# Direct making of all powers of the poles, and a weight that multiplies the inputs

**Profiler page.** How to read it: one execution, slowest core, us unless ns; L and a number is a source line. 1 busy time by engine, 2 the same in 40 slices (tenths; PEclk the granted TensorE clock), 3 DMA queues, 4 the chain that set the end, 5 groups by cost and what they waited for, 6 DMA issues and landing times.

```text
span 265.6 us, 4363 instructions; the slowest of 8 cores (261.4 to 265.6 us)
## 1 busy us (share of the span) xinstructions
PE 201.8 (76%) x1526; PEld 176.8 (67%) x1526; DVE 220.5 (83%) x555; ACT 101.7 (38%) x231; POOL 126.7 (48%) x206
## 2 busy tenths in 40 slices
PE   0579940007969898931599999999799999999992
PEld 0534540007969898830488788787688999989892
DVE  5989999999999999467968888898568978597663
ACT  2094020001554848462346666766524221120100
POOL 7899999994000000105756888788704112050300
PEclk9999995555799999995558999999999999999998
DMA  4999940000000000000000000000000020100202
GB/s 107 294 321 301 325 147 0 0 0 0 2 1 2 0 4 2 0 0 0 2 0 0 4 0 1 4 1 0 2 0 0 2 80 0 65 16 0 81 0 79
DMA packets 5719, 12.27 MB, mean 46 GB/s; under 512 B 577, under 2 KB 3521, under 8 KB 5186
## 3 DMA queue, kind: packets, MB, share of 16 engines
q1 hardware_dynamic: 5698, 12.00, 14.4%
HBM read 9.90 MB, written 2.10 MB: 45 GB/s over the span
## 4 chain that ended last, share of the span: by engine, by line
PE 45%; DVE 41%; issue 6%; ACT 5%; DMA 1%; POOL 0%; DVEq 0%
DVE much_d L340 7%; DVE fine_d L343 7%; PE psum L1226 7%; PE psum L1234 7%; PE psum L1296 6%; PE psum L1298 6%; PE psum L1297 6%; PE psum L1231 2%; ACT zb L658 2%; DVE res L882 2%; PE psum L1256 1%; DVE tmp_d L307 1%; PE psum L1327 1%; DVE ex L732 1%; DVE tmp_d L306 1%
## 5 line engine op out<-in xcount | busy, mean ns | idle before, releaser
L1180 PE MATMUL psum<-much_d,fine_d 128*64 128x64 f32 x256 | 34.2, 237 | 29.6 <-DVE much_d L861 29.6
L1180 PEld LDWEIGHTS psum<-much_d,fine_d 128*64 128x64 f32 x256 | 27.6, 150 | 31.0 <-DVE much_d L861 30.7
L616 ACT ACTIVATE kt<-psum 64x256 f32<-64x256 f32 x32 | 19.3, 604 | 47.1 <-PE psum L1181 46.9
L1181 PE MATMUL psum<-much_d,fine_d 128*64 128x64 f32 x256 | 33.6, 235 | 0.0
L1296 PE MATMUL psum<-wbh,xh 128*128 128x324 f32 (+1 forms) x96 | 33.4, 348 | 0.0
L1298 PE MATMUL psum<-wbh,xl 128*128 128x324 f32 (+1 forms) x96 | 32.5, 338 | 0.0
L1297 PE MATMUL psum<-wbl,xh 128*128 128x324 f32 (+1 forms) x96 | 32.5, 338 | 0.0
L498 POOL TENSOR_TENSOR rsk<-rsk,powers 128x3 f32<-128x3 f32 (+1 forms) x2 | 1.4, 715 | 56.7 <-DVE rsk L875 56.7
L1181 PEld LDWEIGHTS psum<-much_d,fine_d 128*64 128x64 f32 x256 | 27.6, 151 | 0.0
L524 POOL TENSOR_TENSOR wbl<-wraw,wbh 128x580 fp32r<-128x580 f32 x16 | 24.8, 1552 | 0.0
L1226 PE MATMUL psum<-zb,w 128*128 128x128 f32 x128 | 20.3, 307 | 3.2 <-ACT zb L658 3.2
(11 more groups left out here) (253 smaller groups left out, 546.0 us busy)
## 6 DMA issues: line engine op xcount, KB each, us to landing
wraw<-wcat_t SPq DMA_DIRECT2D x4, 1160.0 KB, 15.0
w<-w_t SPq DMA_DIRECT2D x2, 1024.0 KB
out<-h SPq DMA_DIRECT2D x8, 162.0 KB, 3.8
out<-h SPq DMA_DIRECT2D x4, 188.0 KB, 2.2
winm<-win_t SPq DMA_DIRECT2D x1, 512.0 KB, 6.8
woraw<-wout_t SPq DMA_DIRECT2D x1, 512.0 KB, 14.5
lbraw<-lora_b SPq DMA_DIRECT2D x1, 512.0 KB, 14.5
bbase<-bbase_in SPq DMA_DIRECT2D x1, 512.0 KB, 14.2
```

Source lines behind the costliest of these rows:

```text
L616: ins = a(kt[half * FINE:(half + 1) * FINE, :, :, h0:h0 + GH].rearrange("p a c h -> p h a c"), psum[0:FINE, ROTATED[s % 4], :].rearrange(" ...
L1180: mm(o, fine_d[:, s % DB, 0, h], much, start=True, stop=False)
L1181: ins = mm(o, fine_d[:, s % DB, 1, h], much, start=False, stop=True)
```

**Starting point.**

- median of 3 runs: 267.27 us (267.24 to 268.15)
- profiled execution: 267.43 us, span of its slowest core 265.6 us
- spans of the 8 cores: 261.4 to 265.6 us
- busy: DVE 83%, PE 76%, PEld 67%, POOL 48%, ACT 38%
- chain that ended last: PE 45%, DVE 41%, issue 6%, ACT 5%

**Computes.**

```python
def _s4d_kernel(log_dt, C, B, inv_A_real, A_imag, L):       # C is the input x, (32, 128, 64, 2)
    dt = jnp.exp(log_dt)
    Cc = C[..., 0] + 1j * C[..., 1]
    Bc = B[..., 0] + 1j * B[..., 1]
    A = -jnp.exp(inv_A_real) + 1j * A_imag
    dtA = A * dt[:, None]
    Cc = Bc[None, :, :] * Cc
    Cc = Cc * (jnp.exp(dtA) - 1.0) / A
    ell = jnp.arange(L, dtype=jnp.float32)                  # L = 1024
    V = jnp.exp(dtA[:, :, None] * ell)
    return 2.0 * jnp.einsum('chn,hnl->chl', Cc, V).real
...
h = _s4d_kernel(...)                                        # (32, 128, 1024)
h = h + tower(layernorm(h))                                 # in-projection, 4 layers, out-projection
h = h + experts(layernorm(h))                               # base product and gated low-rank product
```

**Patch.** No power is a product of other powers any more. The 8 powers c, the 7 powers 8 b and the 15 powers 64 a are made directly: ScalarE writes the multiples of the turns and the exponentials of the multiples of the decay, VectorE takes the whole turns off, ScalarE takes sines and cosines, VectorE multiplies them by the exponentials. The weight's last part moves from GpSimd to VectorE, as a quotient that GpSimd prepares times exp(dtA)-1; it now multiplies the inputs, once for all heads, into `xw`, which the batches read in place of the inputs.

```diff
-BITS = 10
-PLACE = (0, 1, 2, 4, 5, 3, 7, 8, 10, 11)
-POWERS = 13
-ONCE, TWICE, THRICE = (slice(4 + i, 11 + i, 3) for i in range(3))
+NEAR = 8
+STEPS = (1.0, 8.0, 64.0)
...
+        xw = held(front, "xw", [P, 2, H, C])
+        tab_d = held(front, "tab_d", [P, 2, 2, H, NEAR])
...
-        def tables(eng, step, near, far, z, tmp, n_heads):
-            tt = eng.tensor_tensor
...
-        def sides(eng, much, rest, fine1, fine2, x, t, near, far):
+        def sides(eng, much, rest, fine1, fine2, t, near, far):
             tt = eng.tensor_tensor
             wide_x, wide_a = ([P, GH, COARSE, C],) * 2
             wide_p = [P, GH, 8, 8]
-            for dst, xs, part in ((much, x1s, 0), (rest, x2s, 1)):
-                yield tt(dst.rearrange("p h (a c) -> p h a c", c=C), xs[:, x, :].unsqueeze(2).broadcast_to(wide_x),
+            for dst, part in ((much, 0), (rest, 1)):
+                yield tt(dst.rearrange("p h (a c) -> p h a c", c=C), xw[:, part, t, :].unsqueeze(2).broadcast_to(wide_x),
                          far[:, part, :, t].rearrange("p a h -> p h a").unsqueeze(3).broadcast_to(wide_a), ALU.mult)
...
             pool.wait_ge(s_poles, 1)
             pool.wait_ge(s_par[1], 16)
             tt(mod, a_, a_, ALU.mult)
-            step(tt(w_re, b_, b_, ALU.mult))
-            tt(mod, mod, w_re, ALU.add).then_inc(s_mod, 1)
+            step(tt(na, b_, b_, ALU.mult))
+            tt(mod, mod, na, ALU.add)
+            tt(nu_re, par[:, B_IM], b_, ALU.mult)
+            tt(nb, par[:, B_RE], a_, ALU.mult)
+            tt(nu_im, par[:, B_RE], b_, ALU.mult)
+            step(tt(nc_, par[:, B_IM], a_, ALU.mult))
+            tt(nu_re, nu_re, nb, ALU.subtract)
+            tt(nu_im, nu_im, nc_, ALU.add).then_inc(s_numer, 1)
             for k in range(EARLY):
                 rotation(k)
...
-            pool.wait_ge(s_half, 1)
-            pool.wait_ge(s_frac, 2)
-            step(tt(one_c, sh, sh, ALU.mult))
-            step(tt(one_c, one_c, one_c, ALU.add))
-            tt(less1, em1, one_c, ALU.subtract)
...
-            tt(w_re, w_re, inv2, ALU.mult)
-            tt(w_im, w_im, inv2, ALU.mult).then_inc(s_weight, 1)
...
+            act.wait_ge(s_lam, 1)
+            act.wait_ge(s_const, 2)
+            for j in range(1, COARSE):
+                ins = a(mag_f[:, j - 1], low, ACT.Exp, scale=STEPS[2] * j)
+            ins.then_inc(s_mag, 1)
             act.wait_ge(s_turns, 1)
-            for bits in (range(6, BITS), range(6)):
-                for k in bits:
-                    ins = a(turn[:, PLACE[k]], turns, ACT.Copy, scale=float(1 << k))
-                ins.then_inc(s_turn, 1)
+            act.wait_ge(s_vecs, 16)
+            for j in range(NEAR):
+                ins = a(turn_n[:, 0, :, j], turns, ACT.Identity, bias=vec(PHASE), scale=float(j))
+            ins.then_inc(s_mult, 1)
+            act.wait_ge(s_base, 1)
+            for j in range(1, COARSE):
+                ins = a(turn_f[:, j - 1], base_t[:, 1], ACT.Copy, scale=float(j))
+            ins.then_inc(s_mult, 1)
+            for j in range(1, NEAR):
+                ins = a(turn_n[:, 1, :, j], base_t[:, 0], ACT.Copy, scale=float(j))
+            ins.then_inc(s_mult, 1)
+            for half in range(2):
+                for j in range(1, NEAR):
+                    ins = a(mag_n[:, half, :, j], low, ACT.Exp, scale=STEPS[half] * j)
+                ins.then_inc(s_mag, 1)
             a(sh, turns, ACT.Sin, scale=TWO_PI / 2)
-            a(sn, turns, ACT.Sin, scale=TWO_PI).then_inc(s_half, 1)
-            act.wait_ge(s_vecs, 16)
-            for group, bits in enumerate(GROUPS):
+            a(sn, turns, ACT.Sin, scale=vec(SIG)).then_inc(s_half, 1)
+            def trigonometry(group, turn, cosines, sines, sign):
                 act.wait_ge(s_frac, group + 1)
-                a(whole[:, bits], turn[:, bits], ACT.Abs).then_inc(s_abs, 1)
-                a(zsin[:, bits], turn[:, bits], ACT.Sin, scale=vec(SIG))
+                a(cosines, turn, ACT.Abs).then_inc(s_abs, 1)
+                a(sines, turn, ACT.Sin, scale=vec(sign))
                 act.wait_ge(s_abs, group + 1)
-                a(zcos[:, bits], whole[:, bits], ACT.Sin, bias=vec(HALF_PI), scale=-TWO_PI).then_inc(s_trig, 1)
+                a(cosines, cosines, ACT.Sin, bias=vec(HALF_PI), scale=-TWO_PI).then_inc(s_trig, 1)
+            trigonometry(0, turn_n[:, 0], tab_d[:, 1, 0], tab_d[:, 0, 0], NSIG)
+            trigonometry(1, turn_f[:], far_d[:, 0, 1:COARSE], far_d[:, 1, 1:COARSE], SIG)
+            trigonometry(2, turn_n[:, 1], tab_d[:, 0, 1], tab_d[:, 1, 1], SIG)
...
-            def decay_next(k):
-                d = decay[:, PLACE[k]]
-                return stt(decay[:, PLACE[k + 1]], d, 2.0, d, ALU.add, ALU.mult)
...
+            dve.wait_ge(s_turns, 1)
+            for i, m in enumerate(STEPS[1:]):
+                ts(base_t[:, i], turns, m, None, ALU.mult)
             step(exp_series(2, 1))
...
+            whole_turns(base_w[:], base_t[:])
             step(exp_series(3, 1))
+            tt(base_t[:], base_t[:], base_w[:], ALU.subtract).then_inc(s_base, 1)
...
             dve.wait_ge(s_const, 2)
-            for group in range(2):
+            for group, (turn, whole) in enumerate(((turn_n[:, 0], tab_d[:, 1, 0]), (turn_f[:], far_d[:, 0, 1:COARSE]),
+                                                   (turn_n[:, 1], tab_d[:, 0, 1]))):
+                dve.wait_ge(s_mult, group + 1)
+                step(whole_turns(whole, turn))
+                tt(turn, turn, whole, ALU.subtract).then_inc(s_frac, 1)
+            dve.wait_ge(s_numer, 1)
+            step(ts(inv2, mod, 0.5, None, ALU.mult))
+            step(v.reciprocal(inv2, inv2))
+            dve.wait_ge(s_vecs, 16)
+            ts(inv2s, inv2, vec(SIDE), None, ALU.mult)
+            step(tt(q_re, nu_re, inv2, ALU.mult))
+            tt(q_im, nu_im, inv2s, ALU.mult).then_inc(s_quot, 1)
+            dve.wait_ge(s_half, 1)
+            stt(one_c, sh, 2.0, sh, ALU.mult, ALU.mult).then_inc(s_one, 1)
+            dve.wait_ge(s_one, 1)
+            stt(wa, one_c, 1.0, em1, ALU.subtract, ALU.mult).then_inc(s_one, 1)
+            dve.wait_ge(s_one, 2)
+            step(tt(less1, wa, one_c, ALU.add))
+            step(stt(rot, em1, 1.0, sn, ALU.add, ALU.mult))
+            dve.wait_ge(s_quot, 1)
+            tt(wa, q_re, less1, ALU.mult)
+            tt(wb, q_im, rot, ALU.mult)
+            tt(na, q_re, rot, ALU.mult)
+            step(tt(nb, q_im, less1, ALU.mult))
+            stt(w_re, wa, -1.0, wb, ALU.mult, ALU.subtract)
+            tt(w_im, na, nb, ALU.subtract).then_inc(s_weight, 1)
+            def seeded(group, table, magnitude):
                 dve.wait_ge(s_trig, group + 1)
-                for part, turned_ in enumerate((zcos, zsin)):
-                    for dst, m in places(group, part, near=tab_d, far=far_d, z=z_d):
-                        ins = stt(dst, decay[:, m], 1.0, turned_[:, m], ALU.add, ALU.mult)
-                ins.then_inc(s_seed, 1)
-            dve.wait_ge(s_seed, 2)
-            doubled = tables(v, step, tab_d, far_d, z_d, tmp_d, H)
+                tt(table, table, magnitude.unsqueeze(1).broadcast_to(table.shape), ALU.mult).then_inc(s_seed, 1)
+            dve.wait_ge(s_mag, 3)
+            seeded(0, tab_d[:, :, 0], mag_n[:, 0])
             dve.wait_ge(s_weight, 1)
-            dve.wait_ge(s_vecs, 16)
-            ts(wtop, w_im, vec(NBOT), -1.0, ALU.mult, ALU.mult)
-            step(ts(wbot, w_re, vec(NBOT), None, ALU.mult))
-            stt(tab_d[:, 1, 0, :, 0], w_re, vec(TOP), wtop, ALU.mult, ALU.add)
-            stt(tab_d[:, 0, 0, :, 0], w_im, vec(NTOP), wbot, ALU.mult, ALU.add).then_inc(s_lin, 1)
-            dve.wait_ge(s_lin, 1)
-            for j in range(3):
-                doubled(j)
+            dve.wait_ge(s_x, 32)
+            wide_w = [x.unsqueeze(2).broadcast_to([P, H, C]) for x in (w_re, w_im)]
+            tt(xw[:, 0], x1s[:], wide_w[0], ALU.mult)
+            tt(xt[:, 0], x2s[:], wide_w[1], ALU.mult)
+            tt(xw[:, 1], x2s[:], wide_w[0], ALU.mult)
+            tt(xt[:, 1], x1s[:], wide_w[1], ALU.mult).then_inc(s_xt, 1)
+            dve.wait_ge(s_xt, 1)
+            tt(xw[:, 0], xw[:, 0], xt[:, 0], ALU.add)
+            tt(xw[:, 1], xw[:, 1], xt[:, 1], ALU.subtract).then_inc(s_xw, 1)
+            seeded(1, far_d[:, :, 1:COARSE], mag_f[:])
+            seeded(2, tab_d[:, :, 1], mag_n[:, 1])
+            dve.wait_ge(s_xw, 1)
+            dve.wait_ge(s_seed, 3)
             def batch(i):
                 wait(dve, s_kp, i - DB + 1)
                 wait(dve, s_dvm, i - DB + 1)
-                if i == 0:
-                    dve.wait_ge(s_x, 32)
-                for ins in sides(v, much_d[:, 0, u], much_d[:, 1, u], fine_d[:, u, 0], fine_d[:, u, 1], x, x, tab_d, far_d):
+                for ins in sides(v, much_d[:, 0, u], much_d[:, 1, u], fine_d[:, u, 0], fine_d[:, u, 1], x, tab_d, far_d):
```

More of the change, by code:

```diff
@@ L65 @@
 DB = 3
-GROUPS = (slice(7, POWERS), slice(0, 7))
 ROUND = 1.5 * 2.0 ** 23
@@ L78 @@
```

(89 more changed lines are left out.)

**After the run.** Change in run time: -4.3%.

| | before | after |
|---|---|---|
| median | 267.38 us (267.24 to 268.15, 4 runs) | 255.99 us (254.91 to 256.73, 4 runs) |
| profiled execution | 267.43 us | 256.73 us |
| span of its slowest core | 265.6 us | 254.9 us |
| batch 0 starts on VectorE | 55.19 us | 42.52 us |
| last sum of the 16 batches ends | 108.86 us | 97.71 us |

The ratio is 0.957, with a 95% interval of 0.955 to 0.960. The start of the batches moved by 12.67 us, their end by 11.15 us, the tower's start by 11.15 us and the end of the profiled span by 10.7 us. So the tables gained 12.7 us, the batches gave 1.5 us back, and nothing behind them changed much. The two profiled executions are read on their slowest cores; VectorE's first instruction starts at 3.04 us before and at 2.89 us after, so that 0.15 us of each shift is that of the input.

The account below looks back on a forecast made before the run. The prediction took VectorE, with its tables of powers and then 16 batches, to set the end until about 103 us. It summed 267.3 - 10.2 - 1.7 + 0.6 = 256.0 us, within 252.5 to 260.0.

Parts of the forecast that it names:

- the largest term: In the tables ahead of the batches: directly made powers leave VectorE less work, so batch 0 starts 10.2 us earlier.
- The forecast of 10.2 us for the start of the batches: VectorE's tables: three products in 10.3 us, weighted inputs about 4.5 us; batch 0 starts at 45 us instead of 55.2.
- dearer writes on ScalarE: In the tables: 29 strided writes might cost 0.1 us more each, ending the tables at 46 us, not 44; 45 taken.
- ScalarE stayed off the path: ScalarE in the tables: small instructions end near 22.5 us, all its work near 37 us, or 40 with costlier strided writes.
- The risk that was named for a slower kernel: ScalarE ahead of the sines: small instructions take 0.45 us, not 0.21, adding 14 us; kernel 270 us; chance of slower 0.03.
- The step that failed: GpSimd beside the early batches: without its weight chain its rotations end some 13 us earlier, saving the batches 1.7 us.
- The 0.6 us for TensorE at half clock: In the first batches: TensorE begins at half clock as before but is fed faster, so 0.6 us is given back.

**Why the prediction was right, and which of its steps were not.**

The prediction gave 256.0 us and the kernel took 255.99 us, against 267.38 us before. That it came so close is luck: three of its terms were off, by 2.5 us too little gain in the tables, 3.2 us too much in the batches and 0.6 us taken off for nothing, and these errors cancel. The mechanism of the largest term held.

**The main cause, as forecast.** VectorE sets the time up to the end of the batches, and it makes the tables with far less work. Before, its complex products and the placing of the weight stood from 32.4 to 55.2 us, 22.8 us in 34 operations, behind seeds (the few powers that were made directly) of 7.1 us. After, the tables want three products, which take 8.9 us from start to start, in place of both; the weighted inputs add 3.8 us and the weight itself, moved to VectorE, 5.0 us (1.2 of them for a reciprocal that VectorE had made before as well, further ahead). What stands ahead of the seeds before, and ahead of the weight after, ends 0.5 us earlier (24.82 us for 25.29): taking the whole turns off got 4.5 us dearer (9.0 us busy for 4.4), but the chain that doubled up the decays, 4.6 us busy, is gone, and so is the reciprocal. 22.8 + 7.1 - 8.9 - 3.8 - 5.0 + 0.5 make 12.7 us, by which the batches start earlier (42.52 us for 55.19). In both kernels the chain that ended last runs through VectorE here, and from 14 us to the end of the tables VectorE has no gap.

The runs bear it out. With nine far powers made by complex products again, the batches started 4.4 us later and the kernel took 259.27 us, 3.3 us more; for the two near tables the gain is read from the timelines and was not tried alone. With the rotations of GpSimd taken out of the way in both kernels, the change moved the start of the batches by 11.7 us and the time by 11.6 us (263.24 to 251.65 us). Not all of the 12.7 us is less work: the six products of 1152 elements took 9.0 us in the kernel before, where they met the weight chain on GpSimd, and 8.0 us in the run with nine far powers by products, where they met only short rotations. And without the last rotations the tables of the kernel before ended 1.0 us earlier. So some 2 us, an estimate from these two differences, is GpSimd's work that the old tables met and the new ones do not pay for.

**The forecast of 10.2 us for the start of the batches was too small, by 2.5 us.** It priced VectorE's products of 2048, 3840 and 2048 elements at 10.3 us, by a row of the kernel before in which an operation of 1152 elements took 1.49 us. They took 8.9 us. Two things were in that row. GpSimd had slowed it: the same size took 1.34 to 1.48 us in the run with nine far powers by products, and 1.39 to 1.61 us in the kernel before. And a wider operation costs less for each element: 1.35 us for 1152 is 1.17 ns an element, 4.24 us for 3840 is 1.10 ns, against the 1.29 ns of the row. The six operations on the inputs were priced at 4.5 us and took 3.8 us. Another 0.7 us was set aside for dearer writes on ScalarE, which never held VectorE up. The weight was ready at about 29.8 us, forecast for 29.5.

**ScalarE stayed off the path, as forecast.** It was to end at 37 us, or 40 with dear strided writes; it ended at 37.5 us, and VectorE never waited for it. The forecast's 0.21 us for a small activation held for the 30 that write without gaps. The 29 that write every eighth element took 1.9 us more than that in all, and waits for VectorE added 0.9 us, so the small ones ended at 24.3 us, not 22.5. The nine wide instructions gave this back, with 11.4 us for 13. The risk that was named for a slower kernel, 0.45 us each, did not come: the dearest took 0.32 us.

**The step that failed: GpSimd ends its rotations 13 us earlier, and the batches win 1.7 us by it.** The weight chain of 17 us did leave GpSimd, and only 2.8 us of new work on the weight's numerator came to it. But its rotations took 46.6 us (15.4 to 62.0 us) where they had taken 33.6 us in two parts. So they ended 1.1 us earlier, and the batches lost 1.5 us. An operation of GpSimd that meets one of VectorE waits until that one is over: one of 64 elements took 4.20 us beside VectorE's product of 3840. The new tables are made of such wide products, and of wide operations on the turns ahead of them, so the short rotations crawled through them. The widest one (54 to 62 us) still fell on the batches, now on batches 3 and 4 instead of 0 and 1, and the rotations of 64 and 128 elements fell on batches 0 to 2. The batches' excess over 50.1 us (16 times 3.13) was 3.6 us before and 5.1 us after. The 1.7 us was also too small for what it meant: had GpSimd been out of the way, the batches would have won 3.5 us, as they did in the kernel before with the last two rotations moved behind them.

In the kernel after, with the last two rotations moved behind the batches, the excess was 0.4 us and the kernel took 251.65 us; with VectorE's wide products split in pieces of 512 elements GpSimd ended at 51.6 us, but VectorE's tables took 4.0 us longer, and the kernel took 257.33 us.

The Trainium skill (SBUF — State Buffer, "SBUF: two separate sides") says that a VectorE operation with two inputs in SBUF and a GpSimd operation that reads SBUF take a shared pair of ports as an exclusive lock for the whole instruction, and that the other blocks fully. The trace agrees: 4.20 us on GpSimd beside 4.24 us on VectorE, and the end of both falls within 0.2 us.

**The 0.6 us for TensorE at half clock was not called for.** On the profiled core the granted clock between 42.5 and 52 us was 1.00 (2.4 GHz), where it had been 0.50 (1.2 GHz) in the first batches before (55.2 to 66 us). On the other seven cores it was 1.00 on five, 0.95 on one and 0.76 on one. The stretches of this core after the change:

```profile
42.50:52.00 9.50, 4.78 (x70) 4.31 (x68) 9.42 (x13) 2.42 (x4) 9.03 (x15) 1.00 0.00 0
52.00:63.00 11.00, 6.51 (x64) 6.14 (x64) 10.90 (x13) 5.07 (x11) 9.66 (x12) 0.69 0.00 1
```

The columns of this table by stretch are the stretch, its length, the busy time of TensorE's products, its weight loads, VectorE, ScalarE and GpSimd, the granted clock, and DMA. What TensorE did before it fits the trace, though no run tried it alone: ScalarE gives the mean that the centred weights wait for only behind its sines, at 37.4 us, so TensorE's small products run from 37.8 to 43.1 us, and it stands idle for 3 us ahead of the batches, where before it had stood idle for over 20. The clock still fell between 52 and 63 us, to a mean of 0.69 on this core, without a cost: with the rotations moved away and a granted clock of 0.76 between 42 and 52 us, VectorE's batches kept to 3.13 us, and so they did in the kernel before with the rotations moved away, at 0.60 between 54.2 and 66 us.

The sum of the terms: forecast 10.2 + 1.7 - 0.6 = 11.3 us, measured 12.7 - 1.5 = 11.2 us up to the end of the batches, and 11.4 us in the medians.

**The other part of the change.** Multiplying the inputs by the weight is not itself a gain: done alone in the kernel before, it made it 2.7 us slower (270.06 us). Beside directly made tables it is the cheaper choice, as the weight on the first near table instead took 259.27 us, 3.3 us more.

**What to carry to other kernels.**

A table of powers that is completed by complex products costs six passes for each new part; where ScalarE is idle, an exponential, a sine and a cosine of each entry leave VectorE four (two to reduce the turns, two for the magnitude), in few wide operations. When work leaves an engine that shares its time with another, do not move the rest of its work forward by that much: look at how long the operations are that it will now meet, and where its widest ones will fall. Work whose result is wanted late, as here the last rotations, is best put where the other engine is idle; that was worth 4.3 us after the change and 4.2 us before it.

**What the runs showed of the hardware.**

- VectorE's `tensor_tensor` of 512 elements starts every 0.60 us with GpSimd idle. Beside GpSimd's operations of 256 elements, which alone take 0.61 us, both engines start one only every 1.02 us or so: they alternate. With wide operations GpSimd waits (0.3 us of work took 4.20 us); with the same work in pieces of 512 elements VectorE waits (5.7 us for 4.2 us).
- The seeds of the kernel before, `scalar_tensor_tensor` of 128 to 384 elements in part with strided writes, took 7.1 us for 3,328 elements, 2.1 ns each; the products after the change 8.9 us for 7,936 elements, 1.1 ns each. Which of the form, the stride and the smallness makes the difference was not tried.
- ScalarE's activation of 128 elements costs 0.21 us in a row of its like, and 0.25 us where it writes every eighth element. With a bias from memory as well it took 0.32 us; these were also another function, and no run tells the two apart.
